# Expert layers: four of the eight shared up products inside the first four turns of the expert loop, and no shared output tile ahead of it

## The edit

`late` and `up` for tiles 0 to 3 stay ahead of the loop. Tiles 4 to 7 all use bank 5 and are made in turns 1 to 4: the up behind the gate and up products of that turn, the multiplication behind VectorE's products of that turn. An up waits for the latest earlier multiplication that read its bank. The loop starts after the fourth multiplication instead of the eighth, and the shared output tile 0 (bank 5 too) goes behind the loop, ahead of tile 1.

```diff
-UP_BANK = ((3, 6, 7, 0, 1, 3, 6, 7), (0, 3, 1, 2, 6, 7, 0, 3))
+UP_BANK = ((3, 6, 7, 0, 5, 5, 5, 5), (0, 3, 1, 2, 5, 5, 5, 5))
+AHEAD = 4
...
-                for c in range(2 * FT):
+                for c in range(AHEAD):
                     late(c)
                 for it in range(1, GROUPS + 3):
                     if it <= GROUPS:
...
+                    if it <= 2 * FT - AHEAD:
+                        late(AHEAD + it - 1)
                     if it >= 3:
...
                     if bank in UP_BANK[l][:c]:
-                        pe.wait_ge(sh_late, l * 2 * FT + UP_BANK[l].index(bank) + 1)
+                        pe.wait_ge(sh_late, l * 2 * FT + c - UP_BANK[l][:c][::-1].index(bank))
                     hidden(c, bank, wsu).then_inc(sh_up, 1)
...
-                for c in range(early, 2 * FT):
+                for c in range(early, AHEAD):
                     up(c)
                 pe.wait_ge(rows_ready, l + 1)
-                pe.wait_ge(sh_late, l * 2 * FT + FT)
-                shared_out(0)
 
                 if l == 0:
                     pe.wait_ge(ld_gu, 16)
                     pe.wait_ge(ld_dn, 16)
-                pe.wait_ge(sh_late, (l + 1) * 2 * FT)
+                pe.wait_ge(sh_act, (l + 1) * 2 * FT)
+                pe.wait_ge(sh_late, l * 2 * FT + AHEAD)
                 for it in range(GROUPS + 3):
...
                         mm.then_inc(gu_mm, 1)
+                    if 1 <= it <= 2 * FT - AHEAD:
+                        up(AHEAD + it - 1)
                     if 2 <= it <= GROUPS + 1:
...
-                for n in (1, 2, 4, 5):
+                pe.wait_ge(sh_late, (l + 1) * 2 * FT)
+                for n in (0, 1, 2, 4, 5):
                     shared_out(n)
```

## The program it belongs to

```python
def _moe_forward(x, router_w, router_bias, gate_w, up_w, down_w, sh_gate_w, sh_up_w, sh_down_w):
    ...                                   # routing: topk_idx, topk_w, tok_table, w_table
    xg = flat[tok_table]
    g = jnp.einsum('ecd,efd->ecf', xg, gate_w)
    u = jnp.einsum('ecd,efd->ecf', xg, up_w)
    y = jnp.einsum('ecf,edf->ecd', jax.nn.silu(g) * u, down_w)
    out = jnp.zeros_like(flat).at[tok_table.reshape(-1)].add((y * w_table[..., None]).reshape(-1, d))
    sg = jnp.einsum('nd,sfd->nsf', flat, sh_gate_w)
    su = jnp.einsum('nd,sfd->nsf', flat, sh_up_w)
    out = out + jnp.einsum('nsf,sdf->nd', jax.nn.silu(sg) * su, sh_down_w)
    return out.reshape(b, t, d)
...
x = x + _L0_attn_a_ref(_layernorm(x, axis=-1), ...)
x = x + _L0_ffn_ref(_layernorm(x, axis=-1), ...)
x = x + _L0_attn_b_ref(_layernorm(x, axis=-1), ...)
x = x + _L0_ffn_ref(_layernorm(x, axis=-1), ...)
```

## Baseline

| what | us |
|---|---|
| median of 3 runs | 775.03 (771.42 to 776.54) |
| profiled execution: time, span | 773.17, 771.2 |
| TensorE (PE) matmuls busy, whole span | 726.6 (94%) |
| VectorE (DVE), ScalarE (ACT), GpSimd (POOL) busy | 505.4, 314.0, 188.5 |
| PE busy in 476 to 486, first layer, into the loop | 9.76 of 10 |
| PE busy in 486 to 512, the loop | 25.98 of 26 |
| PE busy in 710 to 720, second layer, into the loop | 9.76 of 10 |
| PE busy in 720 to 747, the loop | 26.42 of 27 |

### Its profile

The page is one execution under the profiler, slowest core; times in us unless marked ns, Lnnn a source line. Parts: engine busy times, 40 slices in busy tenths (PEclk is TensorE's granted clock), DMA queues, the critical chain, the costliest instruction groups (busy, mean ns, idle before and its releaser), DMA issues. The chain is left out here.

```text
span 771.2 us, 12879 instructions
## 1 busy us (share of the span) xinstructions
PE 726.6 (94%) x4394; PEld 448.2 (58%) x4394; DVE 505.4 (66%) x1460; ACT 314.0 (41%) x825; POOL 188.5 (24%) x214
## 2 busy tenths in 40 slices
PE   5989999999999999997999979999799999989997
PEld 3446566566666656555888844567344545554556
DVE  5978787787878778785322863645665555747755
ACT  2565454556545554553120021422255554513330
POOL 1542233223223323330000016540100000002760
PEclk9999999999999999999999979999899999999999
DMA  9902000010000000000007372228200000000327
GB/s 321 336 5 69 1 1 1 23 45 0 0 0 28 0 0 0 0 1 1 1 0 320 144 287 73 79 102 304 89 1 2 1 2 1 29 28 21 101 83 272
DMA packets 23440, 53.44 MB, mean 69 GB/s; under 512 B 4061, under 2 KB 16736, under 8 KB 23009
## 3 DMA queue, kind: packets, MB, share of 16 engines
q1 hardware_dynamic: 20032, 44.33, 16.0%
q0 software_dynamic: 3360, 8.48, 3.5%
HBM read 45.71 MB, written 15.73 MB: 80 GB/s over the span
## 5 line engine op out<-in xcount | busy, mean ns | idle before, releaser
L904 DVE TENSOR_REDUCE negmax<-ps 128x1 f32<-128x512 f32 (+3 forms) x128 | 56.9, 486 | 63.2 <-PE ps L1289 63.2
L1239 PE MATMUL ps<-w_qkv_a,xnT 128*128 (+2 forms) x256 | 90.7, 499 | 0.7 <-ACT xnT L583 0.7
L1286 PE MATMUL ps<-kT,qT 128*128 128x512 f32 (+3 forms) x256 | 88.5, 468 | 1.6 <-DVE qT L865 1.0
L967 DVE TENSOR_REDUCE b_qk<-ps 128x2 f32<-128x1024 f32 (+3 forms) x64 | 49.6, 821 | 41.2 <-PE ps L1451 41.2
L1303 PE MATMUL ps<-pT,vA 128*128 128x512 f32 (+3 forms) x256 | 75.9, 439 | 0.0
L529 POOL TENSOR_TENSOR hrs<-hve,half 128x5 f32<-128x5 f32 x32 | 37.5, 1171 | 155.5 <-DVE hneg L880 155.5
L503 POOL TENSOR_TENSOR ln_rs<-ln_ve,half 128x4 f32<-128x4 f32 x8 | 8.5, 1058 | 269.5 <-DVE ln_ve L785 269.5
L634 ACT ACTIVATE probs<-ps,negmax 128x512 f32<-128x512 f32 (+3 forms) x128 | 67.0, 561 | 8.4 <-DVE negmax L904 8.4
L1239 PEld LDWEIGHTS ps<-w_qkv_a,xnT 128*128 128x128 f32 x256 | 47.7, 196 | 36.0 <-issue 32.6
L614 ACT ACTIVATE nq<-ps,hnm,hrs 128x128 f32<-128x128 f32 x160 | 59.7, 470 | 14.4 <-POOL hnm L531 11.9
L1303 PEld LDWEIGHTS ps<-pT,vA 128*128 128x128 f32 x256 | 46.2, 190 | 29.1 <-issue 15.3
(11 more groups left out here) (187 smaller groups left out, 1341.7 us busy)
## 6 DMA issues: line engine op xcount, KB each, us to landing
z_rows<-in_nought SPq DMA_DIRECT2D x2, 4096.0 KB, 17.5
w_down<-in_w_down SPq DMA_DIRECT2D x1, 4096.0 KB, 12.8
xg<-z_rows SPq DMA_DIRECT2D x8, 512.0 KB, 5.3
rows<-z_rows SPq DMA_DIRECT2D x8, 512.0 KB, 9.1
w_qkv_a<-in_w_qkv SPq DMA_DIRECT2D x4, 768.0 KB, 5.6
w_gate<-in_w_gate SPq DMA_DIRECT2D x4, 512.0 KB, 3.6
w_o<-in_w_o SPq DMA_DIRECT2D x1, 2048.0 KB, 13.0
xn_rows<-xn SPq DMA_DIRECT2D x4, 512.0 KB, 6.9
```

The source lines that it names most:

```text
L904: op = dve.tensor_reduce(negmax[:, kp, i4:i4 + 1], wide[:, at:at + (i4 + 1) * P], AX, ALU.max, negate=True)
L967: op = dve.tensor_reduce(bqk[b][:, n, head:head + 2, BD], ps[:, bank:bank + 2, at:at + (n + 1) * P], AX, ALU.max, negate=True)
L1239: mm = pe.matmul(dst, xnT[:, k, col:col + P], w, start=(k == 0), stop=(k == KT - 1))
L1286: pe.matmul(wide[:, at:at + (i4 + 1) * P], qT[:, st, h, i4 * P:(i4 + 1) * P], kT[:, st, 0:(i4 + 1) * P], start=True, stop=False)
```

## Expected

TensorE was taken to set the time. The sum, 0.9 - 0.65 us in the first layer and about 1.7 - 0.56 in the second, gave some 1.4 us slower: 776.2 us, between 772.5 and 779.5.

## On the chip

Run time stayed within half a per cent, up by 0.39%.

The changed kernel takes 775.61 us (median) against 773.35 us; the ratio is 1.0039 with a 95% interval of 1.0030 to 1.0048. That is slower by some 3.0 us (0.0039 x 773.35), between 2.3 and 3.7. The medians differ by only 2.3 us; the averages, with one far outlier of each kernel left aside, are 776.3 and 773.3 us, because 13 of 40 executions of the changed kernel took 777 to 780 us. The profiled execution took 777.19 us, with a span of 775.1 us (before: 773.17 and 771.2).

A forecast was written before the change was run, and what follows sets the result against it.

The forecast's parts named there:

- two waits at the loop's start: Loop start: TensorE waits uncovered for the fourth multiplication (0.9 us, first layer) and the first gather (1.1 to 2.4 us, second).
- TensorE's work is only moved: Both expert layers: four up products of about 1.76 us each and the 1.89 us shared tile move; TensorE saves nothing.
- The first layer: First expert layer: 0.9 us of new waiting for the fourth multiplication at the loop's start, less 0.65 us behind the loop.
- The wait for the scattered rows: Behind the first layer's loop: the 0.65 us gap closes because the loop ends up to a microsecond earlier.
- The first gather's landing in the second layer: Second layer's loop start: rows land up to 712, a gap of 1.1 to 2.4 us, summed as about 1.7.
- the 0.56 us wait of the kernel before: Early turn of the second layer: TensorE's 0.56 us wait for VectorE's product, subtracted in the sum as a gap closed.
- the ups on one bank would hardly wait inside the turns: Inside the loop: 1.08 us of other matmuls cover most of each up's wait for the earlier multiplication; about 0.1 us left.
- The strongest way to a larger loss: Eight ups in the loops each wait 1.0 us, gathers another late: about 785 us; slower by over 1% had chance 0.04.

## Looking back

### Why the prediction was right in direction and short in size

The forecast was a small loss of about 1.4 us, within 1%, from work that no longer covers two waits at the loop's start. The measured loss is some 3.0 us (ratio 1.0039, interval 1.0030 to 1.0048). The direction and the mechanism were right; three terms were too small or missing.

That the stated 776.2 us lies so near the measured 775.61 is in part luck. It was reckoned from 775.03 us, the median of three executions of the kernel before; 39 executions put that kernel at 773.35. The base was 1.7 us too high and the loss 1.6 us too small.

The main cause: in the second expert layer the loop now reaches the first gathered rows before they have landed. TensorE waits 1.22 us for the first group's rows and 0.94 us for the second's, where the last four up products and a shared tile had covered the gathers before. With the change in the second layer alone the ratio was 1.0033; in the first layer alone it was 1.0005. With one more up product moved back ahead of the wait in both layers, and six of the eight still inside the turns, the ratio was 0.9995, no loss at all. And 1.72 us of useless extra matmul work put into that pause left the loop's end where it was, to 0.01 us, against the kernel with the change in the second layer alone. By the profiles the loss adds up: 0.68 us in the first layer, 1.93 in the second at the full clock and some 0.5 for a lower clock (an estimate, below) make 3.1.

- **That TensorE's work is only moved, so that gains can come only from closing gaps: right.** Its busy time was 726.6 us and is 728.8. The lower clock is the likely reason: with the change in either layer alone, both profiled without that spell of low clock, it was 726.7 and 726.4. (The forecast's 1.76 us for one up product is 1.74 by its own 12.18 us for seven, which changes nothing.)
- **The first layer, forecast as 0.9 us of new waiting less 0.65 us of old: 0.68 us measured, not 0.25.** The new wait was 1.08 us: 0.11 us of handover, 0.69 of multiplication, 0.28 of the way back. The forecast named 0.27 and 0.69 and the way back, which is 0.96 before the last of them. The wait for the scattered rows did vanish, but not because the loop ends earlier, as forecast: it ended 0.40 us earlier, and the reading back of the rows started as much earlier with it (516.73 us against 517.14), which leaves the gap between them. The shared tile of 1.7 us that now stands behind the loop fills it: TensorE came to the weighted rows 1.32 us later than before (522.29 against 520.97). Left out of the sum was what the ups cost inside the turns. The loop lasts 511.83 - 476.46 = 35.37 us against 512.23 - 484.09 = 28.14; four ups at their old pace (12.02 us for seven, so 1.72 each) account for 6.88 of the 7.23. The remaining 0.35 us is work broken into pieces and short waits for the one bank; how much of each was not measured.
- **The first gather's landing in the second layer, forecast as a gap of 1.1 to 2.4 us and set into the sum as 1.7: in the range, 1.22.** It fell at the low end because the gather's landing counts from the start of its issue: 2.97 us from there to the waiting transpose. For the upper end the forecast had added the 1.1 us of issue and the 2.9 us of landing. The Trainium skill, "Perfetto Trace Analysis", section "DMA Instruction — SWDGE (GPSIMD)", says that such an instruction's end in a profile is the end of descriptor writing and not of the data's movement. The trace agrees: the instruction ended after 1.09 us.
- **The second gather: missed.** The gathers start 1.3 to 1.4 us apart, and the loop asks for the second group's rows right after the first two transposes, 0.41 us of work. So a loop that starts on the first landing waits again, 0.94 us, where the kernel before lost 0.24 us to a copy. The 0.5 us too much in the term for the first gather hid about half of this. With both waits, and the 0.56 us wait of the kernel before gone as forecast, the second layer took 62.55 us at the full clock (with the change in that layer alone) against 60.62: 1.93 us, where about 1.1 was forecast.
- **TensorE's clock: missed.** In the profiled execution the granted clock went down from 1.00 to 0.50 (1.2 GHz) right after the pause, for about 3.5 us, and an up product there took 2.91 us instead of 1.98. Nearly the same waits at the full clock gave a second layer 1.60 us shorter. In 13 of 40 executions the clock over the span was 0.982 or less, and these took 778.3 us against 775.4. If each of the 13 had this spell, it makes up a third of 1.60 us, some 0.5 us, of the average loss. This is an estimate: the 2.9 us between the two groups is more than the spell, so the clock differs elsewhere too (from 550 to 560 us it was 0.73 before, 0.70 in the changed kernel and 0.83 with the change in the second layer alone), and the kernel before has executions at 0.982 or less as well, 7 of 35. With the extra product in the pause none of 12 executions was below 0.983, and the ratio was 1.0022. The Trainium skill, "TensorE: Matmul & The Clock Gate", section "What's actually happening", has the clock at one of two levels, and no other, by how busy the engine was. The trace agrees: 1.00 and 0.50, with values between only in windows that hold a change.
- **That the ups on one bank would hardly wait inside the turns: right.** The up of turn 2 follows the matmuls ahead of it by 0.70 us (480.75 - 480.05), where the same 16 matmuls take 0.57 in other turns: 0.13 us of waiting, against 0.1 forecast. The strongest way to a larger loss, a full handover for each of the eight ups, didn't come about.

What stays open: why the clock falls in about a third of the executions when the waits ahead of it are the same. The profile with the change in the second layer alone shows 1.25 and 0.88 us of waiting with no fall behind them. No run was made to settle it.

### What to carry to other kernels

Before work is moved out from ahead of a loop, list what that work covers, and look past the loop's first input: here the second group's gather was due 0.4 us of work after the first, but landed 1.3 us after it. Work that goes into a loop's turns is best taken from behind the point at which the first inputs have landed; one product of 1.7 us in each layer, left ahead of the wait, was worth the whole 3 us. Where a wait isn't covered, its price can be a spell at half clock as well as the wait itself.

### What the runs showed of the hardware that was not expected

- A pause of TensorE of 2.57 us (from the end of the ups at 710.44 to 713.01), with only 0.41 us of matmuls in it, was followed by about 3.5 us at half clock in one execution, and a pause of 2.54 us (709.59 to 712.13) by none in another kernel's profile with the same order in that layer.
- A full extra product (four matmuls, 1.72 us) in such a pause cost nothing to 0.01 us, and in 12 executions of that kernel the span's granted clock never went below 0.983.
- Indirect gathers that GpSimd issues 1.3 to 1.4 us apart land at the same spacing: 2.97 and 2.93 us from the start of their issue to the transposes that waited for them.
